# Attention stack loads: six per group in place of twelve, with weight columns reordered and shift rows loaded by part

**Profile.** How to read it: one execution, slowest core, us unless ns; L and a number is a source line. 1 busy time by engine, 2 the same in 40 slices (tenths; PEclk the granted TensorE clock), 3 DMA queues, 4 the chain that set the end, 5 groups by cost and what they waited for, 6 DMA issues and landing times.

```text
span 2608.1 us, 51150 instructions
## 1 busy us (share of the span) xinstructions
PE 2454.3 (94%) x16660; PEld 1207.0 (46%) x16660; DVE 2041.9 (78%) x6823; ACT 1855.4 (71%) x4292; POOL 983.9 (38%) x1810
## 2 busy tenths in 40 slices
PE   4499999999999999999999999999999999999994
PEld 3244444444444445444444444444444444443333
DVE  2477788788888888888888888888888888888753
ACT  3177777777777777777777777777777777777672
POOL 1122244443334434334443433444343344424243
PEclk8899999999999999999999999999999999999996
DMA  2656545645664664566466456546646654655301
GB/s 87 132 108 107 119 90 118 131 81 126 112 123 92 121 131 78 128 114 121 92 123 131 76 129 114 117 92 127 129 74 133 108 122 92 120 99 74 77 16 61
DMA packets 258137, 275.33 MB, mean 106 GB/s; under 512 B 87248, under 2 KB 187856, under 8 KB 257872
## 3 DMA queue, kind: packets, MB, share of 16 engines
q1 hardware_dynamic: 257872, 272.06, 53.4%
HBM read 169.74 MB, written 100.66 MB: 104 GB/s over the span
## 4 chain that ended last, share of the span: by engine, by line
PE 66%; DVE 14%; ACT 7%; POOL 5%; issue 3%; DMA 2%; SPq 0%; ACTq 0%; DVEq 0%; POOLq 0%
PE a_pv L848 16%; PE a_s L829 16%; PE a_bank L861 13%; PE a_bank L886 6%; DVE a_masked L1025 5%; PE a_bank L906 4%; PE a_bank L891 4%; ACT a_probs L946 3%; PE a_bank L924 3%; DVE p_left L1063 2%; DVE a_row_part L1030 2%; POOL f_xq L1189 2%; PE a_bank L877 2%; POOL f_scaled L1185 2%; PE a_bank L870 1%
## 5 line engine op out<-in xcount | busy, mean ns | idle before, releaser
L946 ACT ACTIVATE a_probs<-a_s 128x512 f32<-128x512 f32 (+3 forms) x3072 | 1404.7, 494 | 446.1 <-PE a_s L829 422.8
L1025 DVE CUSTOM_DVE_ANT_0 a_masked<-a_bank,w_causal 128x128 f32<-128x128 f32 (+3 forms) x2048 | 901.4, 485 | 159.5 <-PE a_bank L861 156.9
L829 PE MATMUL a_s<-a_q,a_k 99*128 99x512 bf16 (+3 forms) x3072 | 992.9, 331 | 21.7 <-ACT a_probs L946 19.1
L861 PE MATMUL a_bank<-a_k,a_q 96*128 96x512 bf16 (+3 forms) x3072 | 790.1, 327 | 33.8 <-DMA a_q<-scratch_qk 22.6
L1030 DVE TENSOR_REDUCE a_row_part<-a_bank 128x1 f32<-128x512 f32 x1024 | 667.8, 683 | 131.3 <-PE a_bank L861 127.0
L1133 POOL TENSOR_SCALAR_AFFINE_SELECT a_probs<-a_probs 128x512 f32<-128x512 f32 x512 | 325.1, 635 | 898.1 <-ACT a_probs L946 898.1
L848 PE MATMUL a_pv<-a_probs,a_v 128*32 128x512 f32 (+3 forms) x6144 | 656.7, 499 | 5.2 <-POOL a_probs L1133 5.2
L829 PEld LDWEIGHTS a_s<-a_q,a_k 99*128 99x128 bf16 x3072 | 289.5, 97 | 645.6 <-ACT a_probs L946 476.3
L861 PEld LDWEIGHTS a_bank<-a_k,a_q 96*128 96x128 bf16 x3072 | 289.4, 98 | 228.2 <-issue 25.2
L886 PE MATMUL a_bank<-p_xt,w_qk 128*128 128x256 f32 x1024 | 274.7, 393 | 30.9 <-DVE p_left L1063 20.0
L1161 POOL TENSOR_TENSOR p_parts<-p_left,p_parts 128x256 bf16<-128x256 f32 x256 | 174.5, 683 | 307.7 <-ACT p_parts L963 307.6
(11 more groups left out here) (92 smaller groups left out, 1877.6 us busy)
## 6 DMA issues: line engine op xcount, KB each, us to landing
scratch_qk<-p_parts SPq DMA_DIRECT2D x96, 512.0 KB, 5.9
a_k<-scratch_qk SPq DMA_DIRECT2D x384, 128.0 KB, 6.7
a_q<-scratch_qk SPq DMA_DIRECT2D x384, 128.0 KB, 7.2
p_xt<-batch_transposed SPq DMA_DIRECT2D x32, 512.0 KB, 5.1
scratch_v<-p_v SPq DMA_DIRECT2D x32, 512.0 KB, 3.4
a_vin<-scratch_v SPq DMA_DIRECT2D x64, 256.0 KB, 9.6
scratch_out<-a_out_n SPq DMA_DIRECT2D x128, 128.0 KB, 2.6
f_x<-L_attn_batch SPq DMA_DIRECT2D x32, 512.0 KB, 4.1
```

What stands on the lines that cost most here:

```text
L829: nc.tensor.matmul(s_ps[(HG * s + h) % S_BANKS][:, 0:cols], k_stack[buf][0:STACK, h, kt * P:(kt + 1) * P], q_stack[buf][0:STACK, h, first: ...
L861: last = nc.tensor.matmul(into[:, i * n:(i + 1) * n], q_stack[buf][0:ROWS, h0 + i, qt * P:(qt + 1) * P], k_stack[buf][0:ROWS, h0 + i, k0:k ...
L946: nc.scalar.activation(probs[s % PROBS][:, h, 0:cols], s_ps[(HG * s + h) % S_BANKS][:, 0:cols], ACT.Exp, scale=SCALE).then_inc(exp_done, 1)
L1025: last = nc.vector.tensor_tensor_reduce(out=masked[job.bank][:, i * cols:(i + 1) * cols], in0=from_bank[:, i * cols:(i + 1) * cols], in1=W ...
```

**Old kernel.**

| | before |
|---|---|
| time, median of 3 runs | 2616.61 us (2614.53 to 2621.35) |
| profiled execution, its own time | 2609.78 us |
| its span | 2608.1 us |
| TensorE busy | 2454.3 us (94%) |
| VectorE busy | 2041.9 us (78%) |
| ScalarE busy | 1855.4 us (71%) |
| GpSimd busy | 983.9 us (38%) |
| DMA packets | 258137, 275.33 MB |
| main DMA queue, share of 16 engines | 53.4% |
| granted TensorE clock, mean | 0.978 |

**Task.**

```python
qkv = sn_dense(batch, W_qkv, u_qkv, sigma_qkv)
q, k, v = jnp.split(qkv, 3, axis=-1)          # then split into 16 heads of 16
att = jnp.einsum('bhqd,bhkd->bhqk', q, k) * hd ** (-0.5)
att = jnp.where(causal[None, None] == 0, big_neg, att)
x = jnp.einsum('bhqk,bhkd->bhqd', jax.nn.softmax(att, axis=-1), v)
x = sn_dense(x.transpose(0, 2, 1, 3).reshape(b, n, d), W_proj, u_proj, sigma_proj)
...
x = _layernorm(x + attention(x))
x = _layernorm(x + clip(x).astype(float8_e4m3fn).astype(x.dtype) @ weight.T + bias)
```

**Modification.** The columns of the query and key weights are laid within a group with the feature outermost and the head innermost, so that scratch row 4d+h holds feature d of head h, and the four rows of a feature are 8 KB in a row. A stack row (one feature of one part) is then loaded as one piece of 8 KB in place of four of 2 KB. Six loads fill both stacks in place of twelve: for each query part one load of the key parts that it meets and one of the query part, broadcast. The stack rows come in another order, the same in both stacks, with the same products. The shift rows are loaded by three DMAs a half (one part, four heads) in place of four (one head, three parts). The bytes are the same.

```diff
                     for part in range(2):
                         nc.vector.tensor_scalar(
-                            W["qk"][:, c, :, part * GD:(part + 1) * GD],
-                            qkv_raw[:, c, part * D:(part + 1) * D].rearrange("p (g d) -> p g d", g=NG),
+                            W["qk"][:, c, :, part * GD:(part + 1) * GD].rearrange("p g (d h) -> p g d h", h=HG),
+                            qkv_raw[:, c, part * D:(part + 1) * D].rearrange("p (g h d) -> p g d h", g=NG, h=HG),
                             coef[:, 0:1], None, ALU.mult)
...
 def load_stacks(eng, S, T, b, g):
     buf = (NG * b + g) % STACKS
-    for r in range(len(Q_PARTS)):
-        rows = slice(r * HD, (r + 1) * HD)
-        for stack, part, first in ((T["k_stack"], K_PARTS[r], GD), (T["q_stack"], Q_PARTS[r], 0)):
-            src = S["qk"][bass.ds(b, 1), g, part, first:first + GD, :]
-            eng.dma_start(stack[buf][rows, :, :], src.rearrange("a (h d) n -> (a d) h n", h=HG)
-                          ).then_inc(T["stack_loaded"][buf], 16)
+    q_stack, k_stack, loaded = T["q_stack"][buf], T["k_stack"][buf], T["stack_loaded"][buf]
+    row = 0
+    for part in range(3):
+        parts = 3 - part
+        rows = slice(row, row + parts * HD)
+        k_rows = S["qk"][b, g, 0:parts, GD:P, :].rearrange("t (d h) n -> d t (h n)", h=HG)
+        eng.dma_start(k_stack[rows, :, :], k_rows).then_inc(loaded, 16)
+        q_rows = S["qk"][b, g, part, 0:GD, :].rearrange("(d h) n -> d (h n)", h=HG)
+        eng.dma_start(q_stack[rows, :, :], q_rows.unsqueeze(1).to_broadcast([HD, parts, HG * N])
+                      ).then_inc(loaded, 16)
+        row += parts * HD
...
-        stack_load = 16 * (len(Q_PARTS) + len(K_PARTS))
-        shift_load = 16 * HG
+        stack_load = 16 * 2 * 3
+        shift_load = 16 * 3
...
-                        for head in range(HG):
-                            sp.dma_start(q_stack[(NG * it + u) % STACKS][ROWS:STACK, head, x * HALF:(x + 1) * HALF],
-                                         shift_t[x][3 * head:3 * head + 3, :]).then_inc(shift_loaded[x], 16)
+                        stack = q_stack[(NG * it + u) % STACKS]
+                        for part in range(3):
+                            sp.dma_start(stack[ROWS + part:ROWS + part + 1, :, x * HALF:(x + 1) * HALF],
+                                         shift_t[x][part:3 * HG:3, :]).then_inc(shift_loaded[x], 16)
```

**After the run.** The kernel needs nearly the same time, 0.36% less.

| | before | after |
|---|---|---|
| time, median of 12 runs | 2615.62 us (2611.0 to 2621.35) | 2606.07 us (2601.05 to 2612.18) |
| profiled execution, its own time | 2609.78 us | 2611.35 us |
| its span | 2608.1 us | 2608.9 us |
| TensorE busy | 2454.3 us (94%) | 2459.7 us (94%) |
| VectorE busy | 2041.9 us (78%) | 2042.2 us (78%) |

The ratio of the times is 0.9964, with a 95% interval of 0.9953 to 0.9976: 9.4 us faster (6 to 12 us). The two profiled executions don't show it as a whole: the one of before is shorter than all 12 runs of its kernel, the one of after is the second longest of its own. So the two traces are compared stretch by stretch.

What follows compares the result with a forecast made beforehand. The prediction took TensorE to bound the kernel where most loads act, with only the first group's loads on the path. It took 3.6 us, mainly from the start, off 2616.6 us, giving 2613.0 us, range 2605 to 2619 us.

Steps and rivals of the forecast that it cites:

- The likeliest case: Whole kernel: time within 0.3% of before, chance 0.70, against 0.23 for faster and 0.07 for slower by over 0.3%.
- 2.7 us from earlier issues: First group's loads: six issues at some 0.46 us each end at about 81.2 us, 2.7 us earlier than twelve.
- 2 to 3 us from larger pieces: First group's landing: if 8 KB pieces move faster than 2 KB, perhaps 2 to 3 us come off the 8.8 us.
- The steady state gains nothing: Steady stretch: TensorE is busy 986.74 of 1000 us with unchanged work, and loads run two groups ahead, so no gain.
- the change frees SyncE and the DMA engines of work that nobody waits for: Steady state: TensorE waits for a stack load only once, 22.6 us at the start, so fewer loads save no time.
- The start: First group's loads, up to the first maxima matmul: the part on the path, estimated to give 3 to 4 us in all.
- this lag: From the first group's last issue to the first maxima matmul: 8.8 us; if it stays, everything behind starts 2.7 us earlier.
- The feared slowdown: Score matmuls: larger pieces delay shift loads on the same queue, about 0.2 us in each of 64 groups, giving 2626 us.

**Why the prediction was right in its range and wrong in its account.**

Forecast were 2613.0 us, with a range of 2605 to 2619 us, and a gain of 0.14%; measured were 2606.07 us and a gain of 0.36% (0.24% to 0.47%). The time lies in the range, near its lower end. The likeliest case, no difference beyond 0.3%, was narrowly missed. That the time fell into the range is partly luck: the gains that the prediction names at the start, 2.7 us from earlier issues and 2 to 3 us from larger pieces, reach 5.7 us at most, against 9.4 us measured, and half of what was won lies in a place that it put at nothing.

**Main cause.** The time was won in two places, both because the transfers into the stacks run faster (188 GB/s in place of 128 while the first groups load). At the start the first group landed earlier: with six loads in the first two groups only, the kernel took 2612.59 us, ratio 0.9985. Late in the kernel VectorE waited less for a result store that sits behind a group's stack loads on the DMA engines: with six loads in all the other groups only, it took 2609.17 us, ratio 0.9980. The stretch between two result stores there went from 31.99 to 27.29 us. By the traces that late place is the larger one (4.7 us against 2.2 us); the two runs, with gains of 5.2 us (2 to 9) and 3.9 us (1 to 6.5), don't separate them.

**The steady state gains nothing: right.** TensorE is busy 986.6 of 1000 us in both, and between the fourth shift load and the late result store the two traces differ by 0.2 us in 2222.

**The step that failed** was "the change frees SyncE and the DMA engines of work that nobody waits for". Nobody waits for a stack load there, but something waits for a transfer behind it. Among TensorE's waits this showed only as one of 3.5 us for VectorE's row maxima; the releaser of VectorE's own wait before it, 4.20 us for the result store, names the DMA. With two result buffers in place of one, and twelve loads a group as before, the kernel went from 2615.63 to 2604.08 us. In its trace that stretch is 6.3 us shorter, and the end behind it, which has a second wait for the same buffer, 1.7 us.

**The start: right in size, wrong in mechanism.** The prediction gave 2.7 us to fewer issues and 3 to 4 us to the whole; measured were 2.24 us in the trace, up to the first maxima matmul, and 3.9 us in the run with six loads in the first two groups only. The six issues took 0.61 us each and not 0.46, 3.64 us in all against 5.48 us for twelve, and the matmul came 9.0 us behind the last of them, where 8.8 us were forecast to stay. But this lag isn't fixed: it lies between 8.8 and 10.1 us in the four traces in which the first group comes by twelve loads into neighbouring partitions, and the one that issued its last load first, at 82.8 us, started the matmul last, at 92.86 us. Twelve loads spread over the partitions are issued until 86.0 us, later than the 83.9 us of before, and yet the matmul starts at 88.76 us. So with neighbouring partitions, where the DMA engines are busy throughout, the transfer sets the landing; with the rows spread it follows the last issue by 2.7 us. Nor was it the size of the pieces, which the prediction gave 2 to 3 us with no measurement behind it: with twelve loads of 8 KB pieces the kernel took 2615.34 us, ratio 1.0003.

**What made the loads faster** is the partitions that a load writes. Twelve loads into 16 neighbouring partitions each moved 121 to 128 GB/s with the DMA engines busy throughout; six loads into 16 to 48 neighbours 188 GB/s; twelve loads into every sixth partition 214 GB/s with the engines busy 0.74 of the time. The bytes are the same, and so is the number of loads in the first and the last, so the partitions alone are enough. For the six loads it is an inference that the partitions and not their number help; no run parts the two for them. The Trainium skill, page "SBUF — State Buffer", section "Door 1: The DMA port swizzle", says that the bandwidth of a DMA hangs on how many of 16 ports its partitions reach: 4 for partitions 0 to 15, 8 for 0 to 31 or 0 to 63, all 16 only when the upper 64 are among them, at some 27 GB/s a port. The order of the three rates measured here agrees. The first lies 11 to 17% above the page's 109 GB/s for 16 neighbours, and the measured rate is the one that counts here.

**The feared slowdown, shift loads held up by larger pieces, didn't come.** TensorE never waits for a shift row, in either kernel.

**The clock.** The prediction had no term for it. Late in the kernel before, the clock fell to 1.2 GHz behind TensorE's gap of 3.5 us, for some 7 us; after the change the gap is 1.3 us and no fall follows it, which is half of the 4.7 us saved there. At the start, the time at which the clock rises again moved between executions, from 96 to about 129 us over the traces, and the stretch behind the first maxima matmul with it, from 92.6 to 102.2 us. That spread hides the change in a comparison of two single executions. It isn't the whole result either: at the same mean granted clock, 0.978, the kernel before took 2608.8 to 2614.5 us (13 runs, median 2613.3) and the changed one 2606.4 to 2607.1 us (3 runs, median 2606.5), 6.9 us less. The mean clock is 0.976 over the runs of before and 0.979 over those of after, part of which is the late fall that is gone. The traces account for 2.2 and 4.7 us of the 9.4; the remaining 2.5 us lie within the interval of 6 to 12 us. Whether the shorter first wait also lets the clock rise earlier on average was not isolated and stays open.

**What to carry to other kernels.**

A transfer that nobody waits for can still cost time: look for what lands behind it, by following the wait of the engine that made TensorE wait, one link further, to its DMA. Judge a load by the partitions it writes as well as by its bytes, and spread the rows of many small loads over the partitions where their order is free. Where one buffer waits for its own store, a second one may be worth as much as faster transfers: here it gave the kernel before 12 us (8 to 16), against 9.4 us (6 to 12) for the change.

**What the runs showed of the hardware.**

- The same 128 KB load took 6.9 to 7.5 us to land (median) with its 16 rows in neighbouring partitions and 2.7 to 2.8 us with them in every sixth partition; over the kernel the DMA queue's share went from 53.1% to 34.9%. The size of the source's contiguous pieces, 2 or 8 KB, left it at 53.4% and 53.1%.
- SyncE took 0.58 to 0.59 us to issue most of the merged loads and those whose rows go to every sixth partition, and 0.42 to 0.43 us for a load of 16 rows of one part into neighbouring partitions.
- A gap of 3.5 us in TensorE's work, in a stretch in which it was otherwise busy, was followed by 1.2 GHz; one of 1.3 us was not.
